# Second attention of a two-layer block: scores as one fp32r pass over rounded parts, row sums by products with ones, turns one unit later

## The edit

The query and key projections are split into an upper part rounded to fp32r and a rounded rest, written to a scratch tensor in DRAM and read back so that 32 partitions hold the 8 channels of one head four times: queries as upper, lower, upper, lower, keys as upper, upper, lower, lower. The columns of the query and key weights are permuted on the host for that. One fp32r matmul over these 32 partitions and always 256 keys replaces the fp32 matmul with masked queries. The row sums are no longer accumulated by ScalarE: after the value products of each key half, four matmuls of the turned probabilities with a block of ones add the sums into the other columns of the value bank, already laid out as the context is; VectorE inverts these 128 columns directly. The query and key projection runs a batch earlier, TensorE turns unit s - 2 and multiplies the values of unit s - 3 in step s, and ScalarE's copy of the second half stands between the second and the third exponential. Declarations of semaphores, the job list (query and key projections one batch earlier) and the range of steps are left out here.

```diff
@@ -1303,16 +1304,15 @@
             M_ps = bank_b("projected1")
 
             xt = [sbb(f"xt1_{i}", [P, S]) for i in range(2)]
-            q_of = [sbb(f"q1_heads{i}", [P, 4, S]) for i in range(2)]
-            q_raw = sbb("q1_raw", [P, S])
-            kT = [sbb(f"kT1_{i}", [P, S]) for i in range(2)]
+            q_of = [sbb(f"q1_parts{i}", [P, 4, S]) for i in range(2)]
+            k_of = [sbb(f"k1_parts{i}", [P, 4, S]) for i in range(2)]
+            qk = sbb("qk1", [P, 2, S])
+            qk_parts = sbb("qk1_parts", [P, 2, 2, S])
+            ones_of = sbb("ones_of", [P, 4, 32])
             neg = [sbb(f"neg_scores1_{i}", [P, 4, S]) for i in range(3)]
             low = [sbb(f"low1_{i}", [P, 4]) for i in range(3)]
             probs = [sbb(f"probs1_{i}", [P, 4, S]) for i in range(3)]
             probsT = [sbb(f"probsT1_s{i}", [P, KT, 4, P]) for i in range(3)]
-            sums = [sbb(f"sums1_{i}", [P, 4, 4]) for i in range(2)]
-            rinv = sbb("rinv1", [P, H])
-            rinv_c = sbb("rinv1_c", [P, H, C])
             rinvT = sbb("rinv1_T", [P, P])
             ctxT = [sbb(f"ctxT1_{i}", [P, S]) for i in range(2)]
             expert_rows = [sbb(f"expert_rows_{i}", [P, 2, 2, D]) for i in range(2)]
@@ -1375,10 +1380,38 @@
 
             @block.sync
             def _(sp):
-                for b in range(nb):
+                def load(b):
                     if b >= 2:
                         sp.wait_ge(spare_full, job_no["v", b - 2])
                     sp.dma_start(xt[b % 2][:, :], xnT1[b]).then_inc(xt_in[b % 2], 16)
+
+                def write_parts(b):
+                    sp.wait_ge(parts_made, b + 1)
+                    if b >= 1:
+                        sp.wait_ge(q_in[(b - 1) % 2], 32 * ((b - 1) // 2 + 1))
+                        sp.wait_ge(k_in[(b - 1) % 2], 32 * ((b - 1) // 2 + 1))
+                    for i in range(4):
+                        sp.dma_start(qk_rows[:, :, :, i, :], qk_parts[32 * i:32 * i + 32, :, :, :]).then_inc(parts_written, 16)
+
+                def read_parts(b):
+                    sp.wait_ge(parts_written, 64 * (b + 1))
+                    if b >= 2:
+                        sp.wait_ge(lowest, 4 * UB * (b - 1))
+                    for odd in range(2):
+                        sp.dma_start(q_of[b % 2][odd::2, :, :],
+                                     bass.AP(tensor=qk_rows.tensor, offset=0, ap=[[8 * S, 64], [1, 4 * S]])).then_inc(q_in[b % 2], 16)
+                    for odd in range(2):
+                        sp.dma_start(k_of[b % 2][odd::2, :, :],
+                                     bass.AP(tensor=qk_rows.tensor, offset=8 * S * odd + 4 * S,
+                                             ap=[[16 * S, 32], [0, 2], [1, 4 * S]])).then_inc(k_in[b % 2], 16)
+
+                load(0)
+                load(1)
+                for b in range(nb):
+                    write_parts(b)
+                    read_parts(b)
+                    if b + 2 < nb:
+                        load(b + 2)
                     if b >= 3:
                         store(sp, b - 3)
                 for b in range(nb - 3, nb):
@@ -1395,13 +1428,20 @@
                                                     in_offset=bass.IndirectOffsetOnAxis(ap=slot_ids[:, 2 * b + i, k:k + 1], axis=0)
                                                     ).then_inc(gathered[b % 2], 16)
 
-                def query_heads(b):
+                def split(b):
                     pool.wait_ge(spare_free, job_no["qk", b])
-                    for i in range(4):
-                        ins = pool.tensor_scalar(q_of[b % 2][:, i, :], q_raw[:, :], cview["head_scale"][:, i:i + 1], None, ALU.mult)
-                    ins.then_inc(q_ready, 1)
-
-                query_heads(0)
+                    if b >= 1:
+                        pool.wait_ge(parts_written, 64 * b)
+                    pool.tensor_copy(qk_parts[:, 0, :, :].bitcast(F32R), qk[:, :, :]).then_inc(uppers_made, 1)
+                    pool.wait_ge(uppers_made, b + 1)
+                    pool.tensor_tensor(qk_parts[:, 1, :, :].bitcast(F32R), qk[:, :, :], qk_parts[:, 0, :, :], ALU.subtract).then_inc(parts_made, 1)
+
+                pool.memset(ones_of[:, :, :], 0.0).then_inc(ones_set, 1)
+                pool.wait_ge(ones_set, 1)
+                for i in range(4):
+                    pool.memset(ones_of[:, i, C * i:C * i + C], 1.0).then_inc(ones_set, 1)
+                split(0)
+                split(1)
                 gather(0)
                 for b in range(nb):
                     if b + 1 < nb:
@@ -1432,9 +1472,9 @@
                     if name == "qk":
                         act.wait_ge(spare_full, n)
                         if b >= 1:
-                            act.wait_ge(q_ready, b)
-                        act.copy(q_raw[:, :], M_ps[:, 0:S])
-                        act.copy(kT[b % 2][:, :], M_ps[:, S:2 * S]).then_inc(spare_free, 1)
+                            act.wait_ge(parts_made, b)
+                        act.mul(qk[:, 0, :], M_ps[:, 0:S], -(C ** -0.5))
+                        act.copy(qk[:, 1, :], M_ps[:, S:2 * S]).then_inc(spare_free, 1)
                     elif name == "v":
                         act.wait_ge(spare_full, n)
                         if b < 2:
@@ -1452,31 +1492,32 @@
                         w = width(s)
                         if s >= 3:
                             act.wait_ge(turned, s - 2 + wide_before(s - 2))
-                        g, i = s // 4, s % 4
-                        if i == 0 and g >= 2:
-                            act.wait_ge(inverted, g - 1)
-                        for j in range(4):
+                        for j in range(2):
                             act.wait_ge(lowest, 4 * s + j + 1)
                             act.activation(probs[s % 3][:, j, 0:w], neg[s % 3][:, j, 0:w], ACT.Exp,
-                                           bias=low[s % 3][:, j:j + 1], scale=-1.0,
-                                           accum_out=sums[g % 2][:, j, i:i + 1]).then_inc(exped, 1)
-                    u = s - 1
+                                           bias=low[s % 3][:, j:j + 1], scale=-1.0).then_inc(exped, 1)
+                    u = s - 2
                     if 0 <= u < NU1 and half_of(u) == 1:
                         act.wait_ge(turned, u + 1 + wide_before(u + 1))
                         if u >= 3:
                             act.wait_ge(valued, u - 2)
                         act.copy(probsT[u % 3][:, 1, :, :].rearrange("p g q -> p (g q)"), PT_ps[1][:, :]).then_inc(moved1, 1)
+                    if 0 <= s < NU1:
+                        for j in range(2, 4):
+                            act.wait_ge(lowest, 4 * s + j + 1)
+                            act.activation(probs[s % 3][:, j, 0:w], neg[s % 3][:, j, 0:w], ACT.Exp,
+                                           bias=low[s % 3][:, j:j + 1], scale=-1.0).then_inc(exped, 1)
                     for name, b in jobs_at.get(s - 1, ()):
                         move(name, b)
 
             @block.vector
             def _(dve):
                 for s in STEPS:
-                    if s >= 6 and s % 4 == 2 and s // 4 - 1 < 2 * nb:
+                    if s >= 7 and s % 4 == 3 and s // 4 - 1 < 2 * nb:
                         g = s // 4 - 1
                         dve.wait_ge(valued, 4 * (g + 1))
-                        dve.tensor_copy(rinvT[:, :], O_ps[:, P:2 * P]).then_inc(inverse_moved, 1)
-                        dve.wait_ge(inverse_moved, g + 1)
+                        dve.reciprocal(rinvT[:, :], O_ps[:, P:2 * P]).then_inc(inverted, 1)
+                        dve.wait_ge(inverted, g + 1)
                         if g >= 4:
                             dve.wait_ge(spare_full, job_no["out", g // 2 - 2])
                         dve.tensor_tensor(ctxT[g // 2 % 2][:, g % 2 * P:(g % 2 + 1) * P], O_ps[:, 0:P], rinvT[:, :],
@@ -1492,20 +1533,12 @@
                             dve.tensor_tensor_reduce(neg[s % 3][:, j, 0:w], S_ps[j][:, 0:w],
                                                      alibi[:, 4 * j + i, S - w:S], 1.0, 3e38, ALU.add, ALU.min,
                                                      low[s % 3][:, j:j + 1]).then_inc(lowest, 1)
-                    u = s - 1
+                    u = s - 2
                     if 0 <= u < NU1:
                         dve.wait_ge(turned, u + 1 + wide_before(u))
                         if u >= 3:
                             dve.wait_ge(valued, u - 2)
                         dve.tensor_copy(probsT[u % 3][:, 0, :, :].rearrange("p g q -> p (g q)"), PT_ps[0][:, :]).then_inc(moved0, 1)
-                        if u % 4 == 3:
-                            g = u // 4
-                            dve.wait_ge(exped, 16 * (g + 1))
-                            dve.reciprocal(rinv[:, :], sums[g % 2][:, :, :].rearrange("p j i -> p (j i)")).then_inc(one_inverse, 1)
-                            dve.wait_ge(one_inverse, g + 1)
-                            if g >= 1:
```

(56 more changed lines are left out.)

## The program it belongs to

```python
def _L1_attn_ref(x, q_w, k_w, v_w, o_w):
    ...
    q, k, v = (proj(q_w), proj(k_w), proj(v_w))        # (b, 16, 256, 8)
    scores = jnp.einsum('bhid,bhjd->bhij', q, k) / scale
    alibi = -distance[None, :, :] * _slopes(N_HEADS)[:, None, None]
    scores = scores + alibi[None]
    scores = jnp.where(causal[None, None], scores, -jnp.inf)
    attn = jax.nn.softmax(scores, axis=-1)
    out = jnp.einsum('bhij,bhjd->bhid', attn, v)
    out = out.transpose(0, 2, 1, 3).reshape(b, l, D_MODEL)
    return out @ o_w
```

## The kernel as it stood

| what | number |
|---|---|
| time, median of 3 runs (lowest to highest) | 2616.32 us (2611.0 to 2623.82) |
| the profiled execution's own time; its span | 2612.61 us; 2610.9 us |
| PE, DVE, ACT, POOL busy over the span | 89%, 71%, 63%, 31% |
| PE, DVE, ACT, POOL busy of the 100 us from 2400 us on, within the stage | 93.77, 88.15, 92.15, 53.16 us |
| DMA share and granted TensorE clock in these 100 us | 0.14; 1.00 |
| ACT, exponentials of the stage (L1460): 1024, and 1024 accumulator reads | 453.1 us; 191.4 us |
| PE, turns of the stage (L1560), 1536 | 221.8 us |
| from issue to landing: 192 KB (rel_bias), 1024 KB (gate_bc) | 3.5 us; 10.4 us |

### Profiler output for the unedited kernel

One profiled execution on the slowest core, in us unless ns is written; L12 is line 12 of the kernel. 1 busy time (PEld: TensorE's weight loads), 2 busy tenths in 40 slices (PEclk: granted clock), 3 DMA queues, 4 the chain that ended last, 5 costly groups with the idle time before them and its releaser, 6 DMA issues. The chain is left out here.

```text
span 2610.9 us, 90605 instructions
## 1 busy us (share of the span) xinstructions
PE 2320.3 (89%) x34944; PEld 1797.1 (69%) x34944; DVE 1861.7 (71%) x7403; ACT 1638.1 (63%) x5444; POOL 798.8 (31%) x879
## 2 busy tenths in 40 slices
PE   6999999688888998888898897599997999999998
PEld 4788888477777777777777776377775666666665
DVE  7999997467777777777777777112113888888888
ACT  2222222477777776777777775233434999999998
POOL 3555555200111111111111111400004555555552
PEclk9999999799999999999999999699998999999999
DMA  7765643466666766666666664323321011111110
GB/s 237 198 170 137 143 92 78 109 159 161 167 169 167 171 169 157 166 167 159 168 171 163 172 166 105 100 85 98 99 84 45 26 34 26 33 28 31 29 29 16
DMA packets 360915, 305.80 MB, mean 117 GB/s; under 512 B 25384, under 2 KB 328872, under 8 KB 358968
## 3 DMA queue, kind: packets, MB, share of 16 engines
q1 hardware_dynamic: 350008, 272.97, 41.9%
q0 software_dynamic: 10496, 27.28, 3.6%
HBM read 167.47 MB, written 132.69 MB: 115 GB/s over the span
## 5 line engine op out<-in xcount | busy, mean ns | idle before, releaser
L795 ACT ACTIVATE probs<-neg_scores,low 128x256 f32<-128x256 f32 x1024 | 512.1, 502 | 292.1 <-DVE low L926 270.7
L926 DVE CUSTOM_DVE_ANT_0 neg_scores<-scores,rel_bias 128x256 f32<-128x256 f32 x1024 | 373.5, 421 | 252.7 <-PE scores L1077 162.0
L1460 ACT ACTIVATE probs<-neg_scores,low 128x256 f32<-128x256 f32 (+1 forms) x1024 | 453.1, 444 | 55.1 <-DVE low L1492 52.0
L1089 PE MATMUL probsT<-consts,probs 128*128 128x128 f32 x2048 | 332.2, 285 | 98.1 <-ACT probsT_s L812 95.7
L1492 DVE CUSTOM_DVE_ANT_0 neg_scores<-scores,alibi 128x256 f32<-128x256 f32 (+1 forms) x1024 | 304.4, 353 | 60.7 <-PE scores L1548 51.7
L1089 PEld LDWEIGHTS probsT<-consts,probs 128*128 128x128 f32 x2048 | 228.4, 143 | 151.9 <-ACT probsT_s L812 120.5
L755 POOL TENSOR_SCALAR q_heads<-q_raw,consts,q_bias 128x256 f32<-128x256 f32 x128 | 69.2, 553 | 774.5 <-ACT q_raw L781 774.4
L277 POOL TENSOR_TENSOR hid<-hid,gate_bc 128x512 f32<-128x512 f32 x160 | 206.4, 1294 | 191.9 <-DVE hid L452 191.6
L303 ACT ACTIVATE th<-gate_up 128x512 f32<-128x512 f32 x160 | 95.6, 597 | 263.9 <-PE gate_up L518 262.2
L1560 PE MATMUL probsT<-consts,probs 128*128 128x128 f32 x1536 | 221.8, 281 | 35.5 <-ACT probs L1460 32.9
L933 DVE COPY rel_s<-scores 128x768 f32<-128x768 f32 x256 | 243.9, 953 | 3.4 <-PE scores L1077 2.0
(11 more groups left out here) (183 smaller groups left out, 4764.7 us busy)
## 6 DMA issues: line engine op xcount, KB each, us to landing
rel_rows<-rel_s SPq DMA_DIRECT2D x256, 192.0 KB
rel_bias<-rel_rows SPq DMA_DIRECT2D x256, 192.0 KB, 3.5
gate_bc<-gate_rows SPq DMA_DIRECT2D x32, 1024.0 KB, 10.4
rel_rows<-rel_s SPq DMA_DIRECT2D x256, 128.0 KB
rel_bias<-rel_rows SPq DMA_DIRECT2D x256, 128.0 KB, 3.1
packed<-ffn_in SPq DMA_DIRECT2D x8, 1280.0 KB, 15.1
xe<-packed SPq DMA_DIRECT2D x16, 640.0 KB, 4.3
expert_out<-ye POOLq DMA_DIRECT2D x16, 640.0 KB, 7.1
```

The lines of the kernel that those rows point to most:

```text
L795: act.activation(probs[s % 3][:, j, :], neg[s % 2][:, j, :], ACT.Exp, bias=low[s % 3][:, j:j + 1], scale=-1.0, accum_out=sums[s // UB % 2] ...
L926: dve.tensor_tensor_reduce(neg[s % 2][:, j, :], S_ps[:, 512 * j:512 * j + S], bias_of(s)[:, j, :], 1.0, 3e38, ALU.add, ALU.min, low[s % 3] ...
L1089: ins = pe.transpose(PT_ps[:, j * P:(j + 1) * P], probs[u % 3][:, j, kt * P:(kt + 1) * P], ident)
L1460: act.activation(probs[s % 3][:, j, 0:w], neg[s % 3][:, j, 0:w], ACT.Exp, bias=low[s % 3][:, j:j + 1], scale=-1.0, accum_out=sums[g % 2][: ...
```

## Measured

Run time went up by 0.92%.

The changed kernel takes 2640.71 us (median of 10 runs, 2636.62 to 2643.46) against 2615.64 us for the kernel before (median of 10 runs): a ratio of 1.0092 with a 95% interval of 1.0076 to 1.0108, or 25 us more. Its profiled execution took 2650.43 us with a span of 2648.8 us, longer than any of the ten; about 10 us of that lie ahead of the stage of the change, whose first load begins at 1993.87 us instead of 1983.16 us. So the stage is read by itself: from its first load to the end of the span it takes 654.9 us after (2648.8 - 1993.87) and 627.7 us before (2610.9 - 1983.16), 27.2 us more, which is the measured difference within the spread.

What follows compares the result with a forecast made beforehand. The prediction took lockstep steps to cost the larger of PE's and VectorE's part. 1.1 us more a batch, 35 us in all, plus about 10 us of start gave 2616 + 45 = 2661 us; expected 2660 us, range 2605 to 2695.

Steps and rivals of the forecast that it cites:

- picture of the kernel before: In the stage's lockstep, each step costs the larger of the PE and VectorE parts, ScalarE only just below both.
- the change frees ScalarE: On ScalarE, accumulator reads go, and the extra unit of lag removes the turn's wait for the exponentials; no size given.
- The narrow steps: Next batch's narrow reductions, beside wide turn and values: VectorE has only 1.55 us of work, PE sets about 2.5 us.
- products with ones: On PE, they double the value products, so a wide unit pays about 0.4 us more.
- The reciprocal: On VectorE, inverting 128 columns instead of 16 takes about 0.96 us, twice a batch, ahead of the next reduction.
- the balance of 0.2 us more: On VectorE, about 0.96 us of inversion against 242 + 233 + 291 ns that go, twice a batch.
- The start: Before the first scores, two DMA trips and a split in place of the masking: about 10 us more.
- the batch: Steady period of the stage, 18.92 us before: walked through, about 20 us, 1.1 us more, 35 us in all.
- the scores: On PE, the one-pass scores give back some 0.15 to 0.3 us.
- ScalarE as the true pacer: Rival: without ScalarE's waits PE runs dense at about 17.8 us a batch, ending about 2590 us; chance of faster 0.18.

## Looking back

### Why the prediction was right, and where its picture and its sizes were off

The main cause, outright: the row sums made by products with ones, with a reciprocal of 128 columns, cost 1.83 us a batch in the order that the lag of one unit gives (19.62 against 17.79 us). With the old row sums (accumulated by ScalarE, inverted 16 columns at a time and turned) put back alone the kernel took 2586.5 us instead of 2640.71 us, 54 us less. Without the lag the same new sums cost 0.55 us a batch (18.49 against 17.94 us; 2603.43 against 2586.61 us), so the loss belongs to new sums and lag together. Against it stand the one-pass scores, which with the way of their parts shorten a batch by 0.98 us (18.92 to 17.94 us), and 8.7 us of longer start add to it. From kernel to kernel a batch goes from 18.92 us to 17.94 with the scores alone, to 17.79 with the lag as well and to 19.62 with the new sums on top: 0.70 us more in all. Taken in another order these terms are others.

A batch has eight steps, four for narrow units (128 keys) and four for wide ones (256). The new sums lengthen three narrow steps by 0.43, 0.43 and 0.71 us and a wide one by 0.67 us, and shorten another wide one by 0.41 us. Leaving out three quarters of the products with ones took 0.43 us off each of the three narrow steps; a copy in place of the reciprocal took 0.66 us off the two steps in which VectorE inverts.

- The forecast's picture of the kernel before was wrong: a step costs the larger of TensorE's and VectorE's part, and ScalarE is "only just below both". ScalarE was busy for 92.15 of 100 us, above VectorE's 88.15 us, and over two batches the chain of waits (each piece of work followed back to what released it) ran for two thirds through TensorE, for 28.4% through ScalarE's exponentials and for about 1% through VectorE. The sum did not suffer, because it took the old batch as measured and walked only the changed kernel; there the picture fits, as the chain of a batch runs through VectorE and TensorE alone: the change frees ScalarE, as forecast.
- The narrow steps were to become TensorE's, at about 2.5 us, because the lag sets the wide turn and the wide products of the batch that ends beside the narrow reductions of the next, and the products with ones double those products. The sizes are right: products with ones, put at about 0.4 us for a wide unit, took 0.43 us, and the trace has steps of 2.61, 2.36 and 2.52 us from one to the next, the last up to the reciprocal, with VectorE waiting 1.08 us for the scores after the first and 0.82 us after the second. But they did not become TensorE's: the chain ran through it there before too, with a wide turn in the first step and wide products in the first two, and the first step was 2.68 us long already. What grew are the second (2.08 to 2.35 us) and the third (2.22 to 3.72 us, with the reciprocal at its end). The four narrow steps together became 1.37 us longer, the four wide ones 0.66 us shorter. Undoing the lag took 1.13 us off a batch.
- The reciprocal: an estimate of 0.96 us from two smaller ones; measured, 0.953 us. It stands ahead of the next reduction, as forecast, and with a copy in its place a batch took 1.2 to 1.34 us less, about twice the difference of 0.66 us between the two operations. But the balance of 0.2 us more than the three operations that it replaces is one of VectorE's busy time, not of the path: what delays the next reduction is the operation right ahead of it, 0.95 us where a copy took 0.29 us.
- The start: about 10 us more were forecast, without a row to take it from; 8.7 us measured.
- The term that was mis-sized is the batch: 1.1 us more was forecast, 0.70 us measured, and 0.4 us over 32 batches are 13 of the 19 us between 2660 and 2640.71 us. The forecast does not write its walk through the steps out. The narrow steps came out as forecast, so by difference the excess lay in the remaining steps, those that VectorE sets: from the first inversion to the next batch they took 12.13 us (2314.48 to 2326.61).
- What the forecast undervalued, without its showing in that sum: the scores. It gave them 0.15 to 0.3 us a step, which is the right size: before, TensorE needed about 0.43 us from narrow scores to what followed and about 0.64 us for wide ones, now 0.32 us for either. But these pieces were 15.0% of the old chain, in narrow and wide steps alike, and with the scores alone changed the kernel took 2586.61 us, 27 us under the kernel before and in spite of the longer start. Four fp32r matmuls over 32 partitions each take 0.39 us from the first start to the last end, and each of them 378 ns on average; their starts lie 3 to 4 ns apart: they run side by side. The Trainium skill ("TensorE: Matmul & The Clock Gate", Part 3, on packing small matmuls) says that matmuls on different groups of 32 rows overlap, and the trace agrees.
- ScalarE as the true pacer, the strongest way to the other side that the forecast named, at about 2590 us: for the kernel before it is partly true, 28.4% of the chain, but shorter scores alone, with ScalarE's work as it was, won 27 us. With the scores alone changed, at about 17.9 us a batch, ScalarE was busy for 96 of 100 us and held 54% of the chain of waits. The change frees ScalarE by moving its sums to TensorE and VectorE, which set the pace once the lag is in: it fell to 75.83 of 100 us, and waited.

What stays open: why the new sums cost 1.83 us a batch with the lag and 0.55 us without is argued from the chains and not tested. With the scores alone changed ScalarE held 54% of the chain, so that its relief can give something back; with the lag and the old sums no piece of the chain was ScalarE's, and its relief can give nothing. Open is also whether cheaper sums for ScalarE would help with the scores as they are now, and which of lag and place of ScalarE's copy gives the 0.15 us; the two were only moved together, and the timed runs (2586.5 and 2586.61 us) don't show that difference.

### What to carry to other kernels

Where engines hand single buffers to each other in lockstep, a step costs the largest part in it, so work must be judged by the step that it lands in, not by the engine's total: the same products cost nothing beside VectorE's long steps and their full time beside its short ones. A lag that removes one wait also pairs the steps anew; look which long part then stands beside which short one. Before an engine is relieved at the cost of others, ask whether the chain of waits runs through it; an engine busy for 96 of 100 us was not in it here once the lag was in. When a change bundles three things and the sum is a loss of 1%, take each out alone: here one part was worth 27 us and another, with the lag in, threw away 54.

### What the runs showed of the hardware

VectorE's reciprocal grows with the columns, by 5 to 6 ns each: 178 ns for 4, 242 for 16 and 344 for 32 columns out of SBUF and 953 for 128 out of PSUM, where a copy of 128 columns out of PSUM takes 291 ns. For ScalarE, an exponential without the accumulator came 0.30 us after the one before at 128 columns and 0.41 us at 256, against 0.39 and 0.49 us with it: the accumulator read of 187 ns costs only about 0.09 us, because the next exponential starts inside it.
